# Two states per scan in group 0 of a Mamba and mixture-of-experts kernel

### What is the reference?

```python
x = silu(conv(x) + conv_b)
dt = softplus(...)
deltaA = exp(dt[..., None] * A)                       # A = -exp(A_log)
deltaB_u = dt[..., None] * Bm[:, :, None, :] * x[..., None]
_, states = associative_scan(_scan_op, (deltaA, deltaB_u), axis=1)
y = sum(states * Cm[:, :, None, :], axis=-1) + x * D
out = (y * z) @ out_proj_w.T
...
# experts: top 8 of 64 per token, out += c * (silu(x @ wg) * (x @ wu)) @ w2
```

### What does the change do?

Group 0 takes two states at a time. `dA2` and `dbu2` hold two states beside each other, one scan runs over 1024 columns and writes PSUM banks 2 and 3, and column 0 of the second state's decay is kept at zero, so that the recurrence starts anew there. One product of 1024 columns goes to a pair of neighbouring buffers. To have such pairs, four small tensors become one (`pmk`), and two weights another (`wdx`); a zeroing of two columns is added on GpSimd at the start. The projection that was kept in bank 2 until it was copied goes to bank 7, and its copies move. ScalarE waits for the products of group 0 before the loop of the experts, because that loop writes its decays to banks 1 and 2. The scratch for software DMA descriptors goes to 8192 bytes (16384 by default).

```diff
-        dA = sb("dA", [P, 2, L])
-        dbu = sb("dbu", [P, 2, L])
+        pmk = sb("pmk", [P, 4, L])
+        dA2 = sb("dA2", [P, 2, 2, L])
+        dbu2 = sb("dbu2", [P, 2, 2, L])
...
+        H2 = banks[:, 2:4]
...
-        Z_BANK = [PS[i] for i in (0, 1, 2, 3, 1, 2, 4, 5)]
+        Z_BANK = [PS[i] for i in (0, 1, 2, 3, 1, 7, 4, 5)]
...
+            nc.gpsimd.memset(dA2[:, :, 1, 0:1], 0.0).then_inc(consts, 1)
...
-            for q in range(NS // 4):
-                dve.wait_ge(bc_ld[q], 32)
-                if q == 0:
-                    spread_u(0, 0, 0)
-                    pair0(0, 0, 0, hc_first)
-                else:
-                    pair0(0, 2 * q - 1, 0, hc_first)
-                    pair0(0, 2 * q, 0, hc_first)
-            pair0(0, QG - 1, 0, hc_first, ())
+            def spread_two(g, p):
+
+                dve.wait_ge(scan_ok, g * NS + 2 * p - 2 + C)
+                nc.vector.tensor_tensor(dbu2[:, p % 2], dtu[:, g:g + 1].broadcast_to([P, 2, L]), bc[:, 2 * p:2 * p + 2, 0],
+                                        ALU.mult).then_inc(dbv_ok, 2)
+
+            def scan_two(g, p, count):
+
+                dve.wait_ge(dA_ok, g * NS + 2 * p + 2)
+                dve.wait_ge(dbv_ok, count + 2 * p + 2)
+                dve.wait_ge(hc_ok, g * NS + 2 * p + C)
+                nc.vector.tensor_tensor_scan(H2.rearrange("p a l -> p (a l)"), dA2[:, p % 2].rearrange("p a l -> p (a l)"),
+                                             dbu2[:, p % 2].rearrange("p a l -> p (a l)"), 0.0, ALU.mult, ALU.add).then_inc(scan_ok, 2)
+
+            def times_two(g, p, ring):
+
+                dve.wait_ge(scan_ok, g * NS + 2 * p + 2 + C)
+                nc.vector.tensor_tensor(ring[p % len(ring)].rearrange("p (a l) -> p a l", a=2), H2, bc[:, 2 * p:2 * p + 2, 1],
+                                        ALU.mult).then_inc(hc_ok, 2)
+
+            dve.wait_ge(bc_ld[0], 32)
+            spread_two(0, 0)
+            for p in range(QG):
+                scan_two(0, p, 0)
+                if p < QG - 1:
+                    if p % 2:
+                        dve.wait_ge(bc_ld[(p + 1) // 2], 32)
+                    spread_two(0, p + 1)
+                times_two(0, p, first_pairs)
...
-            for n in range(NS):
-                decay(0, n, n % 2)
-                if 11 <= n < 15:
-                    keep_z(n - 7)
+            def decay_two(g, p):
+
+                for j in range(2):
+                    nc.scalar.activation(dA2[:, p % 2, j, j:], dt_sb[:, g, j:], ACT.Exp,
+                                         scale=a_neg[:, g, 2 * p + j:2 * p + j + 1]).then_inc(dA_ok, 1)
+
+            for p in range(QG):
+                act.wait_ge(scan_ok, max(2 * p - 2, 0) + C)
+                decay_two(0, p)
...
             decay(G1, 0, 0)
+            act.wait_ge(hc_ok, NS + C)
...
-    nc = bacc.Bacc("TRN2", target_bir_lowering=False, num_devices=1)
+    nc = bacc.Bacc("TRN2", target_bir_lowering=False, num_devices=1, dynamic_dma_scratch_size=8192)
```

More of the change, by code:

```diff
@@ L70, in program @@
         wring = sb("wring", [P, 4, WCOL])
-        prob = sb("prob", [P, NT, E])
-        mask = sb("mask", [P, NT, E])
-        key = sb("key", [P, NT, E])
-        dA = sb("dA", [P, 2, L])
-        dbu = sb("dbu", [P, 2, L])
+        pmk = sb("pmk", [P, 4, L])
+        dA2 = sb("dA2", [P, 2, 2, L])
+        dbu2 = sb("dbu2", [P, 2, 2, L])
         hc = sb("hc", [P, 2, L])
-        wx = sb("wx", [P, DT, R + 3 * 2 * NS])
+        wdx = sb("wdx", [P, DI + DT * (R + 3 * 2 * NS)])
         parts = sb("parts", [3 * 2 * NS, L], BF16)
         pick = sb("pick", [3 * 2 * NS, 2 * NS], BF16)
-        wdt = sb("wdt", [P, DI])
         wout = sb("wout", [P, DT, DM])
@@ L116, in program @@
         gt = sb("gt", [P, 2 * INTER])
-        hp = sb("hp", [P, L])
-        PS = [ctx.enter_context(nc.psum_tensor(f"bank{i}", [P, 512], F32)) for i in range(8)]
+        banks = ctx.enter_context(nc.psum_tensor("banks", [P, 8, 512], F32))
+        PS = [banks[:, i] for i in range(8)]
+        prob, mask, key = [pmk[:, i].rearrange("p (t e) -> p t e", t=NT) for i in range(3)]
+        hp = pmk[:, 3]
+        dA = dA2[:, :, 0]
+        dbu = dbu2[:, 0]
+        wdt = wdx[:, 0:DI]
+        wx = wdx[:, DI:].rearrange("p (t n) -> p t n", t=DT)
         xT = xw[:, 0].rearrange("p (k t) -> p k t", k=KD)
@@ L140, in program @@
         sp_e = [dA[:, 0], dA[:, 1]] + whole
-        hc_first = whole + [wdt[:], xg[:, 0].rearrange("p j d -> p (j d)"), xg[:, 1].rearrange("p j d -> p (j d)"),
-                            wx[:].rearrange("p t n -> p (t n)")[:, 0:L]] + [
-            f[:].rearrange("p t e -> p (t e)") for f in (mask, prob, key)] + [hp[:], hc[:, 0], hc[:, 1]]
+        xg_f = xg[:].rearrange("p a j d -> p (a j d)")
+        hc_f = hc[:].rearrange("p a l -> p (a l)")
+        pmk_f = pmk[:].rearrange("p a l -> p (a l)")
+        first_pairs = [w_all[:, 2 * i * L:2 * (i + 1) * L] for i in range(3)] + [
+            wdx[:, 0:2 * L], xg_f, pmk_f[:, 0:2 * L], pmk_f[:, 2 * L:4 * L], hc_f]
+        hc_first = [f[:, j * L:(j + 1) * L] for f in first_pairs for j in range(2)]
         hc_end = [hc[:, 0], hc[:, 1], xg[:, 0].rearrange("p j d -> p (j d)"), xg[:, 1].rearrange("p j d -> p (j d)")] + [
-            f[:].rearrange("p t e -> p (t e)") for f in (prob, mask, key)] + [whole[4]]
+            pmk[:, i] for i in range(3)] + [whole[4]]
         u_g = u[:].rearrange("p b d l -> p (b d) l")
@@ L203, in program @@
         bc_v = bc_dram.rearrange("(c n) l -> c n l", c=2)
-        CONSTS = 6
+        CONSTS = 7
         RT_SUB, RT_PROB, RT_MAX, RT_REP, RT_MASK = 2, 5, 5 + NT, 5 + 2 * NT, 6 + 2 * NT
@@ L319, in _ @@
                            allow_small_or_imprecise_dtypes=True).then_inc(consts, 1)
-            pool.wait_ge(consts, 4)
+            nc.gpsimd.memset(dA2[:, :, 1, 0:1], 0.0).then_inc(consts, 1)
+            pool.wait_ge(consts, 5)
             nc.gpsimd.affine_select(out=ident[:], in_=ones[:], compare_op=ALU.is_equal, fill=0.0, base=0,
@@ L769, in decay @@
                     "p a l -> p (a l)")).then_inc(dA_ok, 1)
-            for n in range(NS):
-                decay(0, n, n % 2)
-                if 11 <= n < 15:
-                    keep_z(n - 7)
+            def decay_two(g, p):
[5 more added lines that the diff above has]
+                decay_two(0, p)
+                if p == 5:
+                    keep_z(4)
+                    keep_z(5)
+                if p == 6:
+                    keep_z(6)
+                    keep_z(7)
             def take_x(p, i):
@@ L954, in project_z @@
                     pe.wait_ge(split, 2)
-                if 4 <= g < 6:
-                    pe.wait_ge(z_ok, g - 2)
+                if g == 4:
+                    pe.wait_ge(z_ok, 2)
+                if g == 5:
+                    pe.wait_ge(dt_max, G)
                 if g >= 6:
@@ L963, in project_z @@
                     mm.then_inc(z_ps, 1)
-                if g == G - 1:
+                if g == 5:
                     mm.then_inc(z_ps, 4)
@@ L971, in _ @@
                 project_dt(4 + g)
-            for g in range(4, G):
+            for g in (4, 6, 7, 5):
                 project_z(g)
```

### What did one profiled run look like?

How to read it: one execution, slowest core, us unless ns; L and a number is a source line. 1 busy time by engine, 2 the same in 40 slices (tenths; PEclk the granted TensorE clock), 3 DMA queues, 4 the chain that set the end, 5 groups by cost and what they waited for, 6 DMA issues and landing times.

```text
span 507.4 us, 8721 instructions
## 1 busy us (share of the span) xinstructions
PE 406.8 (80%) x2094; PEld 295.0 (58%) x2094; DVE 430.9 (85%) x647; ACT 248.4 (49%) x469; POOL 325.4 (64%) x281
## 2 busy tenths in 40 slices
PE   1986986046749999899999989899899398469597
PEld 1632332011148888788878867789787154146266
DVE  5479999989959998999999978998999699669874
ACT  1345386042425666565667655666566124155270
POOL 2000678777776788778857728788776477657560
PEclk9787999557659999999999999999999699779879
DMA  8999399722238999999999989999996433323331
GB/s 279 428 426 421 109 347 399 309 94 103 103 115 280 355 365 360 342 366 361 378 340 335 336 326 292 323 354 369 346 339 253 149 99 104 103 85 109 90 93 41
DMA packets 50809, 132.29 MB, mean 261 GB/s; under 512 B 7104, under 2 KB 11200, under 8 KB 48736
## 3 DMA queue, kind: packets, MB, share of 16 engines
q1 hardware_dynamic: 44640, 115.21, 62.0%
q0 software_dynamic: 6144, 16.79, 10.2%
HBM read 88.39 MB, written 43.58 MB: 260 GB/s over the span
## 4 chain that ended last, share of the span: by engine, by line
POOL 26%; DVE 21%; issue 18%; PE 10%; DMA 7%; SPq 7%; another core or an unknown queue 4%; ACT 3%; POOLq 2%; DVEq 1%; ACTq 0%
POOL slot_x L331 13%; DVE bank L583 11%; POOL dbu L339 6%; DMA slot_x<-bc 5%; DVE hc L589 5%; POOL hp L349 4%; SPq L238 4%; PE bank L1016 2%; PE bank L1095 2%; POOL mask L349 2%; DVE gt L603 2%; PE bank L1027 1%; ACT dA L768 1%; PE bank L986 1%
## 5 line engine op out<-in xcount | busy, mean ns | idle before, releaser
L339 POOL TENSOR_TENSOR dbu<-dtu,bc 128x512 f32 x80 | 102.6, 1285 | 57.2 <-DVE bank L583 46.0
L583 DVE TENSOR_TENSOR_SCAN bank<-dA,dbu 128x512 f32<-128x512 f32 x68 | 92.3, 1357 | 25.5 <-ACT dA L768 13.6
L331 POOL DMA_INDIRECT slot_x<-x_sb,slot x64 | 69.0, 1079 | 68.9 <-DMA slot_x<-bc 49.7
L768 ACT ACTIVATE dA<-dt_sb,a_neg 128x512 f32<-128x512 f32 (+1 forms) x68 | 49.2, 725 | 62.2 <-issue 34.3
L583 DVE TENSOR_TENSOR_SCAN bank<-bank,dbu 128x512 f32<-128x512 f32 x60 | 73.7, 1228 | 5.3
L1016 PE MATMUL bank<-x_sb,wring 128*128 128x128 f32 x528 | 66.0, 279 | 0.0
L589 DVE TENSOR_TENSOR hc<-bank,bc 128x512 f32<-128x512 f32 x90 | 61.7, 686 | 4.9 <-POOL hp L349 3.3
L1016 PEld LDWEIGHTS bank<-x_sb,wring 128*128 128x128 f32 x528 | 63.2, 196 | 0.2
L1016 PE MATMUL bank<-x_sb,xw 128*128 128x128 f32 x512 | 62.4, 275 | 0.0
L768 ACT ACTIVATE bank<-dt_sb,a_neg 128x512 f32 x60 | 41.5, 692 | 41.0 <-DVE bank L583 40.7
L1016 PEld LDWEIGHTS bank<-x_sb,xw 128*128 128x128 f32 x512 | 59.7, 192 | 0.0
(11 more groups left out here) (169 smaller groups left out, 724.8 us busy)
## 6 DMA issues: line engine op xcount, KB each, us to landing
xw<-w_moe SPq DMA_DIRECT2D x64, 384.0 KB
wring<-w_moe SPq DMA_DIRECT2D x64, 384.0 KB, 5.0
slot_y<-x_sb SPq DMA_DIRECT2D x66, 256.0 KB, 5.4
slot_x<-bc SPq DMA_DIRECT2D x16, 1024.0 KB, 21.8
bc<-bc_dram SPq DMA_DIRECT2D x8, 1024.0 KB, 17.0
xg<-slot_x SPq DMA_DIRECT2D x16, 512.0 KB, 5.9
xw<-slot_x SPq DMA_DIRECT2D x16, 512.0 KB, 5.7
x_sb<-x SPq DMA_DIRECT2D x2, 512.0 KB, 4.3
```

Of the source, the lines that this page charges most:

```text
L331: pool.indirect_dma_start(slot_x, bass.IndirectOffsetOnAxis(ap=slot[:, t * K + k:t * K + k + 1], axis=0), x_sb[:, t, :], None).then_inc(sc ...
L339: nc.gpsimd.tensor_tensor(dbu[:, j], at(dtu, g), bc[:, bass.ds(n, 1), 0].rearrange("p a l -> p (a l)"), ALU.mult).then_inc(dbu_ok, 1)
L583: nc.vector.tensor_tensor_scan(H[:], dA[:, j] if fall is None else fall, dbu[:, j], 0.0, ALU.mult, ALU.add).then_inc(scan_ok, 1)
L768: nc.scalar.activation(dA[:, j] if fall is None else fall, at(dt_sb, g), ACT.Exp, scale=a_neg[:, bass.ds(g, 1), bass.ds(n, 1)].rearrange(" ...
```

### How long did it take before?

| what | value |
|---|---|
| median of 3 runs | 517.35 us (513.75 to 518.28) |
| profiled execution | 509.23 us, its span 507.4 us |
| busy share of the span: TensorE, VectorE, ScalarE, GpSimd | 80%, 85%, 49%, 64% |
| VectorE scans that read `dA` from SBUF | 68 of 128, 92.3 us |
| GpSimd scatters (`slot_x<-x_sb,slot`) | 64, 69.0 us busy, mean 1079 ns |
| GpSimd idle before the scatters | 68.9 us, 49.7 of them for the zeroing of `slot_x` |
| chain that ended last, GpSimd's scatters in it | 13% of the span |

### What happened to the run time?

Slower: a run takes 1.4% more time than it did.

The changed kernel took 517.01 us (median of 10 runs, 515.73 to 519.95), the kernel before 510.54 us (10 runs, the three known before the prediction among them). The ratio is 1.0136, with a 95% interval of 1.0105 to 1.0166: slower by some 7 us. The profiled executions took 509.23 us before and 519.39 us after, spans 507.4 and 517.6 us.

The account below looks back on a forecast made before the run. The prediction took GpSimd's scatters, not VectorE's scans, to set the end of the stage; VectorE's savings of about 3 us less 0.7 us lay off the chain, so the path sum was zero: 516.8 us, range 512 to 522.

Parts of the forecast that it names:

- the 64 scatters on GpSimd, not the scans on VectorE, set the end of this stage: Group 0 stage: scatters issue every 1.26 us, the last at 140.66; VectorE then idles 4.9 us before the experts.
- a pair of states would cost about 0.4 us less: VectorE, group 0: doubling saves fixed instruction and wait costs, about 0.4 us per pair, 3 us over eight pairs.
- the forecast 142.5: Predicted end of group 0 on VectorE, near 142.5 instead of 144.75.
- 0.7 us later for its two decays: Start of group 0: the first scan now needs two decays, taking some 0.7 us off the 3 us saving.
- nothing of the change lies on the chain, sum zero: Scatter still lands at 143.1, VectorE's idle 4.9 us become about 7, ScalarE's new wait ends early; path sum zero.
- one scatter on GpSimd per 1.26 us: GpSimd beside group 0: 64 scatters of token rows, one every 1.26 us, the last issued at 140.66.
- The halved descriptor scratch: Strongest way to slower: GpSimd waits 2.41 us per landing, not 1.26, for 64 scatters; adds 74 us, 591 us.

### Why was the prediction wrong?

The prediction was 516.8 us in a range of 512 to 522, argued as no change; the measured ratio is 1.0136 (1.0105 to 1.0166), a loss of some 7 us. That the time after, 517.01 us, lies near the forecast is luck: the forecast started from three runs of the kernel before with a median of 517.35 us, and over ten runs that kernel took 510.54 us.

- **That the 64 scatters on GpSimd, not the scans on VectorE, set the end of this stage: right.** After the change group 0 ended on VectorE at 139.40 us, and the experts still began only behind the last scatter, which started at 150.34 us.
- **That a pair of states would cost about 0.4 us less: right.** It took 4.67 us, against 2 x 2.54 us. Group 0 ended at 139.40 us, 3.1 us ahead of the forecast 142.5. The first scan was forecast 0.7 us later for its two decays, but started 1.03 us earlier (103.04 against 104.07), and its only wait was 0.20 us for its own input. And the last scan of the group in the kernel before had been held up by GpSimd (1.85 us in place of 1.23), which the change avoided.
- **That nothing of the change lies on the chain, sum zero: wrong, and this is the step that failed.** It took one scatter on GpSimd per 1.26 us as a given, whatever VectorE does. The main cause of the loss is that a scatter which starts while VectorE runs an instruction with two operands in SBUF waits for that instruction's end. A scan of 1024 columns lasts 2.30 us, so one of three scatters took 1.84 us and not 0.96; all 64 took 6.9 us more (75.9 against 69.0). With the decays and `dtu` of group 0 in PSUM, and the instructions on VectorE as long as before, no scatter of the group took over 1.0 us, the last one started at 142.62 us instead of 150.34, and the ratio to before fell to 1.0071. With VectorE made slower by spare copies, in the same layout as the change, the held scatter took 2.46 us and the ratio rose to 1.0296.
- **Why the old kernel didn't show this:** one state took 2.54 us, just two scatters of 1.27 us, so that every second scatter started 0.12 us before a scan's end and waited 0.01 us. The rows on which the prediction rested were those of two engines in step. Where they were out of step, the trace before did show the interference: the first scatter of the stage, at 104.20, took 1.86 us, and twelve scatters just ahead of the stage (86.51 to 101.49), each of which started inside a VectorE product of two SBUF operands, took 1.02 to 1.15 us. The mean scatter of 1079 ns, where the scatters in step took 956 to 980, was the sign of it on the profile's page before the change.
- **The halved descriptor scratch: the right suspect, with the wrong price.** It was priced as a wait for every landing, 74 us, and dropped as unlikely. The wait comes once: a gap of 2.63 us before the 57th scatter, 2.3 us more than the usual 0.30. The old kernel with the smaller scratch alone has the same gap at the same scatter, and the new one with the operands in PSUM and 12288 bytes has none.

The Trainium skill's page "SBUF — State Buffer", section "Who interferes with whom", says that a VectorE instruction with two SBUF inputs contends with a GpSimd instruction that reads SBUF. Its section "Summary: rules for kernel authors" says that the second of the two to issue is then blocked until the first has finished. The traces agree: a scatter inside a scan takes 1.84 us with both operands in SBUF and 0.96 us with one of them in PSUM.

What stays open is how the loss of time divides. In the traces the held scatters cost 6.9 us and the scratch 2.3 us, in sum 9.2 us, more than the ratio's 7 us (5.4 to 8.5 us by its interval); the two profiled executions lie 10.2 us apart, so the pair that was traced shows more than the median pair. With the operands in PSUM the ratio keeps 0.0071 (3.6 us of 510.54) where the gap explains 2.3 us; the lower end of its interval, 1.0039, is 2.0 us, so nothing beside the gap is needed. The ten executions of that kernel alone lie between 510.21 and 513.50 us, and the times don't settle the shares.

### What carries over to other kernels?

Where GpSimd issues indirect DMAs on the critical path, look at what VectorE runs at the same time: in these runs long instructions with two SBUF operands delayed each issue that started well inside them, and a longer instruction can delay it more (scans of 2.30 us made 0.96 us into up to 2.46). One operand in PSUM took the delay away. Two engines whose periods happen to match, as 2 x 1.27 and 2.54 us did here, can hide the interference in a profile, so a change of either period, even a shortening, has to be checked against the other engine's rhythm.

### What was not expected of the hardware?

- Fewer, larger VectorE instructions slowed another engine's DMA issue without any semaphore between the two: the timeline gives "issue" as the reason for the gap before each scatter, and the wait itself is inside the scatter's own length (1.84, 1.80 and 2.46 us for 0.96).
- A scatter that is held up ends 0.85 to 0.91 us after the holding instruction gives way, and is lengthened by 0.1 us less than the time from its start to that point: by 0.24 for 0.34 us, 0.88 for 0.99 us, 1.50 for 1.61 us (beside the product less, 0.84 for 0.89 us). One reading, which no run here tests, is that the part that waits begins about 0.1 us after the recorded start.
- In all five runs with a scratch of 8192 bytes the 57th scatter of 128 rows starts 2.3 us late, and none behind it does, nor does any of the 64 gathers at the end of the kernel after show such a gap beyond its waits for semaphores. With 12288 and 16384 bytes no scatter does. That the scratch is full after 56 scatters is the likely reading, but no run here shows its content. The Trainium skill's page "DMA: Bandwidth & Descriptors" gives 16 bytes per descriptor ("Terms"), and 9 read and 9 write descriptors per engine for a transfer of 1 MiB to 128 partitions ("The descriptor swizzle"). If a scatter of 128 rows takes as many, and each side of each engine has the 8192 bytes to itself, an estimate by that page is 8192 / 16 / 9 = 56.9 transfers, which agrees with the gap before the 57th.
